# A graph network of four layers: the next batch's first norm, transposes and four query/key chunks placed behind the second attention's last picks, the value bias folded into the output bias

### What is the reference?

```python
h = relu(layernorm(x)); x = x + masked_attention(h)     # 8 heads of 32, softmax over q k^T where adj
h = relu(layernorm(x)); x = x + relu(h @ W_upd + mean over neighbours of (h @ W_msg) + bias)
h = relu(layernorm(x)); x = x + elu(layernorm(gat(h)) * gamma + beta)   # 8 heads, leaky scores s1[i] + s2[j]
h = relu(layernorm(x)); x = x + elu(gat3(h))            # one head, softmax over the first node axis
# masked_attention: (softmax(mask((h Wq + bq)(h Wk + bk)^T / sqrt(32))) @ (h Wv + bv)) @ Wo + bo
```

### Which lines change?

The next batch's nodes are loaded a second time ahead of layer 1 (`x_seen`), and their statistics and shifts are taken between the tiles of layer 1, into tiles of their own. ScalarE normalises them behind the steps of the second attention, TensorE transposes them ahead of the last head's picks and makes the four early chunks behind those picks, with `xn0`, `hT0` and the parts in room that the attention no longer needs. The low part of an early chunk is no longer made by VectorE: TensorE subtracts the f16 high part in PSUM (`less_high`), and ScalarE copies the rest (`rest_part`). The stacks of heads 4 to 7 wait for the front ones. The gathers of heads 0 to 5 are done two heads at a time, and the shares of tiles 4 to 7 come behind the picks of head 0. The value bias is multiplied into the output bias once, at the start (bv Wo is added to bo), and the values are copied from PSUM by ScalarE.

```diff
         def chunk_bank(p):
-            return bank[4 + p] if p < 4 else bank[6 + p % 2]
+            return bank[p] if p < EARLY else bank[6 + p % 2]
...
+        def less_high(pe, b, p):
+            isk, nh = (p // 2) % 2, p % 2
+            pe.wait_ge(S["qk_high"], at("qk_high", b, p + 1))
+            nc.tensor.matmul(chunk_bank(p), minusH[:, :], (KH if isk else QH)[0][:, nh * 512:(nh + 1) * 512],
+                             start=False, stop=True, skip_group_check=True).then_inc(S["qk_rest"], 1)
+        def rest_part(act, b, p):
+            isk, nh = (p // 2) % 2, p % 2
+            act.wait_ge(S["qk_rest"], at("qk_rest", b, p + 1))
+            nc.scalar.activation((KL if isk else QL)[0][:, nh * 512:(nh + 1) * 512], chunk_bank(p), ACT.Identity,
+                                 bias=(bk_c if isk else bq_c)[:, 0:1]).then_inc(S["k_parts" if isk else "q_parts"], 1)
...
@@ scalar
+                    def values(k):
+                        act.wait_ge(S["v_psum"], at("v_psum", b, k + 1))
+                        nc.scalar.activation(V[:, 2 * k:2 * k + 2, :].rearrange("p t d -> p (t d)"), bank[4 + k], ACT.Copy)\
+                            .then_inc(S["v_ready"], 1)
...
-                        if g < NT:
-                            share_copy(g)
+                        if g in copy_after:
+                            share_copy(copy_after[g])
...
+                    if b + 1 < B:
+                        act.wait_ge(S["x_in"], at("x_in", b + 1, 16))
+                        for k in range(NT // 2):
+                            normalise(act, b + 1, 0, k, x_next)
+                        act.wait_ge(S["m_ready"], at("m_ready", b, H * OPS))
+                        for k in range(NT // 2):
+                            hT_pair(act, b + 1, 0, k, k)
                     standardise(0)
+                    if b + 1 < B:
+                        high_part(act, b + 1, 0)
                     standardise(1)
+                    if b + 1 < B:
+                        high_part(act, b + 1, 1)
                     for k in range(NT // 2):
                         if k + 2 < NT // 2:
                             standardise(k + 2)
+                        if b + 1 < B and k < 2:
+                            high_part(act, b + 1, 2 + k)
+                        elif b + 1 < B:
+                            rest_part(act, b + 1, 2 * k - 4)
+                            rest_part(act, b + 1, 2 * k - 3)
...
-                    if b + 1 < B:
-                        for k in range(2):
-                            normalise(act, b + 1, 0, k, x_next)
...
-                        for p in range(EARLY):
-                            high_part(act, b + 1, p)
...
@@ tensor
-                    for t in range(NT):
-                        if t == 4:
-                            pe.wait_ge(S["big_ready"], at("big_ready", b, NT // 2))
+                    for t in range(NT // 2):
                         shares(t)
...
+                        if h == 0:
+                            for t in range(NT // 2, NT):
+                                shares(t)
+                    if b + 1 < B:
+                        pe.wait_ge(S["head_read"], at("head_read", b, H // 2 - 1))
+                        for k in range(NT // 2):
+                            ln_pair(pe, b + 1, 0, k, k)
...
                         if t % 4 == 3:
                             last.then_inc(S["head_psum"], 1)
+                    if b + 1 < B:
+                        pe.wait_ge(S["hT_ready0"], at("hT_ready0", b + 1, NT // 2))
+                        for p in range(EARLY):
+                            early_chunk(pe, b + 1, p)
+                        for p in range(EARLY):
+                            less_high(pe, b + 1, p)
...
-                        if b + 1 < B and j < 2:
-                            for k in (2 * j, 2 * j + 1):
-                                pe.wait_ge(S["wh3_copied"], at("wh3_copied", b, k + 1))
-                                ln_pair(pe, b + 1, 0, k, 4 + k)
-                        elif b + 1 < B and j < 2 + EARLY:
-                            early_chunk(pe, b + 1, j - 2)
...
@@ vector
+                        if b + 1 < B and j % 2 == 0:
+                            if j == 0:
+                                dve.wait_ge(S["x_seen"], at("x_seen", b, 16))
+                            norm_stats(dve, b + 1, steps, 0, j // 2, x_next)
+                        elif b + 1 < B:
+                            shift(dve, b + 1, 0, j // 2)
...
+                    def gather_two(g):
+                        hs = slice(2 * g, 2 * g + 2)
+                        psum = quad[g % 2][:, :].rearrange("p (h t k) -> p t h k", h=2, t=NT)
+                        dve.wait_ge(S["m_used"], at("m_used", b, NT * (2 * g + 2)))
...
+                        nc.vector.tensor_tensor(risen[:, :, :, :], psum[:, :, :, 0:HW],
+                                                rise[:, 1, :, hs].unsqueeze(3).to_broadcast([P, NT, 2, HW]), ALU.mult)
+                        m = steps.did(nc.vector.tensor_tensor(share[:, :, hs, :], share[:, :, hs, :],
+                                                              psum[:, :, :, HW:2 * HW], ALU.subtract))
+                        steps.after(m)
+                        nc.vector.tensor_tensor(share[:, :, hs, :], share[:, :, hs, :], risen[:, :, :, :], ALU.add)\
+                            .then_inc(S["head_read"], 1)
...
-                            if q == 0 and h >= 2:
-                                gather(h - 2, 0, slice(0, NT))
+                            if q == 1 and h >= 2 and h % 2 == 1:
+                                gather_two(h // 2 - 1)
                     gather(H - 2, 0, slice(0, NT))
...
-                    if b + 1 < B:
-                        dve.wait_ge(S["x_in"], at("x_in", b + 1, 16))
-                        for k in range(NT // 2):
-                            norm_stats(dve, b + 1, steps, 0, k, x_next)
-                        for k in range(NT // 2):
-                            shift(dve, b + 1, 0, k)
...
-                        for p in range(EARLY):
-                            low_part(dve, b + 1, p)
```

More of the change, by code:

```diff
@@ L97, in build_program @@
         s1_all = headpairs[:, :].rearrange("p (h n) -> p h n", h=H)
-        QH, QL, KH, KL = (adjT[:, k * DT:(k + 1) * DT, :] for k in range(4))
+        front_parts = pairs16[:, HG * N:H * N].rearrange("p (k n) -> p k n", k=4)
+        QH, QL, KH, KL = ((front_parts[:, k, :], adjT[:, k, :]) for k in range(4))
+        xn0 = headpairs[:, 0:NT * D].rearrange("p (t d) -> p t d", t=NT)
+        hT0 = headpairs[:, 3 * NT * D:4 * NT * D].rearrange("p (c n) -> p c n", c=DT)
         xn = qkparts[:, 0:NT * D].rearrange("p (t d) -> p t d", t=NT)
@@ L113, in build_program @@
             .rearrange("p (t h k) -> p t h k", t=NT, h=H)
-        risen = pbuf[:, :, :].rearrange("p a n -> p (a n)")[:, NT * H * HW:NT * (H + 1) * HW]\
-            .rearrange("p (t k) -> p t k", t=NT)
+        risen = pbuf[:, :, :].rearrange("p a n -> p (a n)")[:, NT * H * HW:NT * (H + 2) * HW]\
+            .rearrange("p (t h k) -> p t h k", t=NT, h=2)
         PU = wide[:, :].rearrange("p (t n) -> p t n", t=NT)
@@ L121, in build_program @@
         wa3 = sb("wa3", [P, DT, 2], f32)
-        bv_b, bo_b, b1_b, gam_b, bet_b = (sb(n, [P, D], f32) for n in
-                                          ("bv_b", "bo_b", "b1_b", "gam_b", "bet_b"))
+        bo_b, b1_b, gam_b, bet_b = (sb(n, [P, D], f32) for n in ("bo_b", "b1_b", "gam_b", "bet_b"))
+        bv_c = sb("bv_c", [P, DT], f32)
         bq_c, bk_c = sb("bq_c", [P, DT], f32), sb("bk_c", [P, DT], f32)
@@ L130, in build_program @@
         identH = sb("identH", [P, P], f16)
+        minusH = sb("minusH", [P, P], f16)
         nhalf = sb("nhalf", [P, NT], f32)
@@ L137, in build_program @@
         shifts = sb("shifts", [P, NT], f32)
+        meanvar0 = sb("meanvar0", [P, NT, 2], f32)
+        vareps0, rstd0, shifts0 = (sb(n, [P, NT], f32) for n in ("vareps0", "rstd0", "shifts0"))
         nmax = sb("nmax", [P, UNITS], f32)
@@ L154, in build_program @@
         f3 = sb("f3", [P, 3 + NH], f32)
-        pair = [ctx.enter_context(nc.psum_tensor(f"pair{i}", [P, 1024], f32)) for i in range(4)]
+        quad = [ctx.enter_context(nc.psum_tensor(f"quad{i}", [P, 2048], f32)) for i in range(2)]
+        pair = [quad[i // 2][:, (i % 2) * 1024:(i % 2 + 1) * 1024] for i in range(4)]
         bank = [pair[i // 2][:, (i % 2) * 512:(i % 2) * 512 + 512] for i in range(8)]
         s1_dram = nc.dram_tensor("s1_rows", (H, N), f32, kind="Internal").ap()
-        w_in, w_small, ident_set, setup_steps = (sem(n) for n in
-                                                 ("w_in", "w_small", "ident_set", "setup_steps"))
+        w_in, w_small, ident_set, setup_steps, bias_psum = (sem(n) for n in ("w_in", "w_small", "ident_set",
+                                                                             "setup_steps", "bias_psum"))
         with nc.Block() as block:
@@ L204, in _ @@
```

(120 more changed lines are left out.)

34 lines of the change are left out of this document (9 added, 25 removed).

### What does the profiler show before the change?

The page is one execution under the profiler, slowest core; times in us unless marked ns, Lnnn a source line. Parts: engine busy times, 40 slices in busy tenths (PEclk is TensorE's granted clock), DMA queues, the critical chain, the costliest instruction groups (busy, mean ns, idle before and its releaser), DMA issues.

```text
span 5674.8 us, 140472 instructions
## 1 busy us (share of the span) xinstructions
PE 4972.6 (88%) x58048; PEld 3872.3 (68%) x58048; DVE 4784.7 (84%) x9620; ACT 3642.3 (64%) x5809; POOL 486.6 (9%) x538
## 2 busy tenths in 40 slices
PE   7979799797997979979799797988979889798897
PEld 5767677676776767767677676776767767677676
DVE  7788887888978889788898888988889887887878
ACT  5657666576665766656666566765667656676665
POOL 0010100101001010010100101001010010100100
PEclk9989899898998989989899898998989989899998
DMA  2110121101111011120111201112011120111200
GB/s 75 39 38 17 39 53 39 38 17 45 47 39 42 13 53 39 39 46 9 53 39 39 50 5 53 39 39 53 2 54 39 39 53 2 53 39 39 53 18 23
DMA packets 124972, 213.98 MB, mean 38 GB/s; under 512 B 23088, under 2 KB 58544, under 8 KB 124336
## 3 DMA queue, kind: packets, MB, share of 16 engines
q1 hardware_dynamic: 104064, 170.47, 10.0%
q0 software_dynamic: 18432, 33.56, 3.4%
q10 hardware_dynamic: 1840, 0.96, 0.1%
HBM read 154.05 MB, written 17.30 MB: 30 GB/s over the span
## 4 chain that ended last, share of the span: by engine, by line
PE 75%; DVE 18%; issue 4%; ACT 1%; POOL 0%; DMA 0%; DVEq 0%; SPq 0%
PE pair L741 17%; PE pair L760 9%; PE pair L689 9%; PE pair L975 8%; PE pair L730 7%; PE pair L887 5%; DVE wide L1191 3%; DVE wide L1199 3%; PE pair L907 3%; PE pair L362 2%; PE pair L778 2%; PE pair L385 2%; PE pair L376 2%; DVE stats L320 2%; PE pair L829 2%
## 5 line engine op out<-in xcount | busy, mean ns | idle before, releaser
L1022 DVE CUSTOM_DVE_ANT_0 zbuf<-pair,maskN 128x1024 f32<-128x1024 f32 x1024 | 1252.3, 1223 | 88.5 <-PE pair L730 72.0
L511 ACT ACTIVATE pbuf<-zbuf,nmax 128x1024 f32<-128x1024 f32 x1024 | 1169.4, 1142 | 96.7 <-DVE nmax L1022 96.7
L741 PE MATMUL pair<-identF,pbuf 128*128 128x128 f32 x8192 | 1110.5, 279 | 20.5 <-DVE wide L1031 20.5
L741 PEld LDWEIGHTS pair<-identF,pbuf 128*128 128x128 f32 x8192 | 886.6, 141 | 212.7 <-issue 183.7
L520 ACT ACTIVATE wide<-pair 128x512 f32<-128x512 f32 x1024 | 611.0, 597 | 440.9 <-PE pair L741 414.3
L605 ACT ACTIVATE zbuf<-headpairs,theta 128x1024 bf16<-128x1024 f32 x768 | 821.2, 1151 | 13.9 <-DVE wide L1199 12.7
L1031 DVE COPY wide<-pair 128x512 f32<-128x512 f32 x1024 | 706.6, 690 | 123.2 <-PE pair L741 103.2
L907 PE MATMUL pair<-adjN,wide 128*128 128x66 f16 x8192 | 574.7, 198 | 214.6 <-DVE wide L1199 185.4
L907 PEld LDWEIGHTS pair<-adjN,wide 128*128 128x128 f16 x8192 | 540.9, 101 | 247.6 <-issue 107.3
L350 POOL TENSOR_TENSOR rstd<-vareps,nhalf 128x2 f32<-128x2 f32 x320 | 253.0, 791 | 4657.2 <-DVE vareps L326 4657.2
L760 PEld LDWEIGHTS pair<-wide,V 128*32 128x32 f32 x16384 | 390.2, 109 | 379.3 <-issue 291.1
(11 more groups left out here) (155 smaller groups left out, 7757.4 us busy)
## 6 DMA issues: line engine op xcount, KB each, us to landing
headpairs<-adjT SPq DMA_DIRECT2D x1024, 64.0 KB, 2.0
headpairs<-s_rows SPq DMA_DIRECT2D x128, 512.0 KB, 7.2
adjN<-in_adj POOLq DMA_DIRECT2D x128, 256.0 KB, 7.2
qkparts<-in_x SPq DMA_DIRECT2D x16, 1024.0 KB, 5.2
out<-x SPq DMA_DIRECT2D x64, 256.0 KB, 2.8
w<-in_L_gnn_W SPq DMA_DIRECT2D x2, 256.0 KB, 8.7
s_rows<-qkparts SPq DMA_DIRECT2D x16, 32.0 KB
wq<-in_L_gnn_Wq SPq DMA_DIRECT2D x1, 256.0 KB, 4.6
```

Source lines behind the costliest of these rows:

```text
L511: nc.scalar.activation(pbuf[:, u % 3, :], zbuf[:, u % 3, :], ACT.Exp, bias=nmax[:, u:u + 1], scale=-1.0, accum_out=den[:, HG * g + r:HG * ...
L741: last = nc.tensor.transpose(bank[4 + half][:, q * P:(q + 1) * P], pbuf[:, u % 3, j * P:(j + 1) * P], identF[:, :])
L1022: nc.vector.tensor_tensor_reduce(out=zbuf[:, u % 3, :], in0=pair[u % 2][:, :], in1=maskN[:, it, :], scale=-1.0, scalar=3e38, op0=ALU.add, ...
```

### How long did it take before?

| what | of the whole span | in 2083.80 to 2103.50 us (between the last picks and layer 3) |
|---|---|---|
| TensorE matmul busy | 4972.6 us, 88% | 0.19 us |
| VectorE busy | 4784.7 us, 84% | 18.42 us |
| ScalarE busy | 3642.3 us, 64% | 7.69 us |
| GpSimd busy | 486.6 us, 9% | 10.84 us |
| granted TensorE clock | 0.947 of full speed | 0.57 of full speed |

### What was expected?

TensorE was taken to bound the third attention; per batch 5.7 - 1.1 + 1.5 - 0.3 = 5.8 us, rounded to 6, in 15 batches gave 90 us gained: 5585 us, range 5530 to 5625.

### Did it help?

The kernel now needs 0.96% less time.

| | before | after |
|---|---|---|
| time, median of 4 runs | 5675.01 us | 5621.93 us |
| range | 5673.59 to 5675.18 | 5615.2 to 5624.28 |
| span of the profiled execution | 5674.8 us | 5620.0 us |
| TensorE matmul busy | 4972.6 us, 88% | 5036.1 us, 90% |
| VectorE busy | 4784.7 us, 84% | 4688.2 us, 83% |

The ratio is 0.9904, with a 95% interval of 0.9891 to 0.9918: 53 us faster, where 90 were forecast; the time lies 3 us inside the slow end of the stated range.

The account below looks back on a forecast made before the run.

Parts of the forecast that it names:

- The work that moved: Third attention, bounded by TensorE: four chunks and sixteen transposes leave it, 8.6 us per batch in 15 of 16 batches.
- The new wait: Third attention's end: VectorE's last scaling of V takes 4.58 us beside GpSimd's bias addition; TensorE waits 2.9, 5.7 remain.
- The second attention: Second attention and its last picks: paired gathers and divided shares save 1.5 us, picks start 1.1 us later.
- Gathers in pairs and divided shares: Second attention: they save VectorE about 1.5 us per batch, as estimated from its rows.
- The transposes ahead of the last picks: Before layer 3: transposes follow eight normalisations, end near 2078.6, and the last picks start 1.1 us later.
- The pause: Between second attention's last picks and layer 3's first transposes: TensorE idles 19.51 us; the chunks fit even at half clock.
- The way to a slower kernel: Pause: half-clock chunks delay exponentials 6.9 us, late normalisations add 4.1; 5.3 us lost per batch, 5754 us; slower: chance 0.04.
- Layer 1 and the value copies: Layer 1 and value copies: moved statistics cost some 0.3 us per batch; copies are off TensorE's path.
- The moved statistics: Layer 1: statistics moved there cost some 0.3 us per batch.

### Why the forecast had the direction and the main term, and put the gain 37 us too high

**The work that moved: right, and the main cause.** It was said that TensorE bounds the third attention and that 8.6 us per batch of transposes and chunks leave it. With GpSimd's bias addition cut from 256 to 4 features, so that it takes 0.24 us, the stretch from the first product to the next batch's first score falls from 37.97 to 29.35 us, by 8.62. With as much work put back into that loop alone, the kernel takes 5680.95 us against 5675 before, and a batch 351.66 us against 351.68: the whole gain of the change comes from there, 4.38 us per batch after what the new wait took back.

**The new wait: right in size, and it was not the whole price.** It was said that VectorE's last scaling of V, held up beside GpSimd's bias addition, would make TensorE wait 2.9 us. The trace shows 2.79 us of idle time in front of the eighth product, and where the clock stays full the loop takes 30.84 us against 27.79 without the wait, 3.05 more. The step that failed is the price of the wait: the sum took 2.9 us off the 8.6 and kept 5.7 per batch. Behind the wait the granted clock stands at half in 8 of 15 batches, and the last product takes 1.4 to 3.0 us longer there, 1.2 us per batch on average. So 4.24 us per batch were lost and 4.38 remained. With the addition cut to 4 of 256 features the wait and the half clock are both gone, and the kernel takes 5552.61 us. The Trainium skill, "SBUF — State Buffer", section "SBUF: two separate sides", calls the port pair that VectorE and GpSimd share an exclusive lock: whichever starts first has it for the whole instruction, and the other blocks. The trace agrees: 4.56 us of scaling beside 4.49 us of addition, 0.35 us without it.

**The second attention: mis-sized, and of the wrong sign in sum.** Gathers in pairs and divided shares were put at 1.5 us of gain; VectorE's last choice ends 0.90 us earlier. The transposes ahead of the last picks were put at 1.1 us of delay, and the first gather comes 1.19 us later after the last choice (5.05 us instead of 3.86). That this size came out is luck, as the path was another: the forecast had the transposes wait for ScalarE's normalisations, but TensorE stands idle 5.24 us ahead of them until VectorE's third paired gather is done. They then run at half clock, and the picks begin 2.34 us behind the end of the last choice instead of 0.15; 1.0 us of that comes back since the picks then run at a higher clock (0.87 on average, 0.59 before). In sum the two cost 0.3 us per batch where 0.4 of gain was expected. Which part of the 0.90 belongs to the gathers and which to the shares was not tried.

**The pause: right.** It was said that the chunks fit there without holding up the chain of normalisations; from the first gather of the last head to layer 3's transposes it is 22.25 us before and after. The way to a slower kernel, in which ScalarE stands in line behind slow chunks, did not come: they took 1.74 us each, at full clock.

**Layer 1 and the value copies: near nothing, as said.** The moved statistics were put at 0.3 us; the stretch that holds them is the same within 0.04 us per batch. With the value copies back on VectorE the kernel takes 5628.87 us, not told apart from 5621.93.

**Left out of the sum: the start of the launch.** Folding the value bias puts a product and VectorE's wait for it ahead of the first batch (its setup begins at 17.58 instead of 15.63 us), and the first batch has the subtraction in PSUM and the copies of the rest on its path with nothing to hide them: the last part is ready at 52.83 instead of 48.20 us. From there to the first score, which waits for a DMA, it is 5.41 instead of 3.97 us; why is not shown. The first score comes at 58.24 instead of 52.17 us. That is 6.1 us, a tenth of what the batches gained. The size holds for this execution: in those of the changed kernel with the addition cut short, with the moved work done again, or with the value copies on VectorE the first score comes at 55.81 to 57.68 us, where TensorE's first two chunks take 3.70 to 5.16 us instead of 5.70 (5.87 before).

Together: 5.8 us per batch were forecast (rounded to 6, 90 us), 3.98 came, 59.7 us in fifteen; less 6.1 at the start, and 1.1 more in the last batch.

### What carries over to other kernels?

Work moved out of a loop that one engine bounds is worth its full time only until the next engine in line; look there for the instruction that was slow and hidden so far, and price it with the work gone. When a wait appears in a loop that ran without one, read the granted clock behind it too. A fold that spares work in every batch may lengthen the one start that nothing hides.

### What did the runs show of the hardware that was not expected?

A wait of one and the same length, 2.79 us after 24 us of products without a gap, left the clock at full speed in 7 batches and at half in 8, for different parts of the last product (mean clock of the loop 1.00, 0.95 or 0.90); with the value copies on VectorE it was at half behind the wait in 9 of 15, and without the wait it was full in all fifteen. The Trainium skill, "TensorE: Matmul & The Clock Gate", Part 1, names two states of the clock, 1.2 and 2.4 GHz; the trace agrees, as whole stretches are at 1.00 or 0.50 and only those that hold a change lie between.
